# Two edge-sum tables per layer become one, with each set's scatters ordered behind the last

**Trace summary.** One profiled execution on the slowest core, in us unless ns is written; L12 is line 12 of the kernel. 1 busy time (PEld: TensorE's weight loads), 2 busy tenths in 40 slices (PEclk: granted clock), 3 DMA queues, 4 the chain that ended last, 5 costly groups with the idle time before them and its releaser, 6 DMA issues. The chain is left out here.

```text
span 7622.0 us, 132079 instructions
## 1 busy us (share of the span) xinstructions
PE 6580.8 (86%) x40274; PEld 4009.3 (53%) x40274; DVE 4170.6 (55%) x11340; ACT 2151.2 (28%) x3838; POOL 2645.1 (35%) x1770
## 2 busy tenths in 40 slices
PE   2549999999986599959999877689999989997999
PEld 0214444444432255534444455478888878886444
DVE  2645544454424345456666656556666656665655
ACT  0211111111111112111111344345554545553221
POOL 1750000000008500002222378666665757312432
PEclk8779999999998799979999999899999999998999
DMA  9673333322117867634555787755555464545664
GB/s 268 127 140 116 109 98 92 109 81 59 43 34 151 155 169 180 176 119 160 172 177 175 242 273 252 231 136 138 141 139 143 127 159 126 143 126 135 183 174 134
DMA packets 823418, 1126.32 MB, mean 148 GB/s; under 512 B 440093, under 2 KB 486053, under 8 KB 822630
## 3 DMA queue, kind: packets, MB, share of 16 engines
q1 hardware_dynamic: 597894, 762.01, 35.9%
q0 software_dynamic: 218176, 318.70, 16.2%
q10 hardware_dynamic: 7200, 44.13, 2.0%
HBM read 615.29 MB, written 508.47 MB: 147 GB/s over the span
## 5 line engine op out<-in xcount | busy, mean ns | idle before, releaser
L1999 DVE SCALAR_TENSOR_TENSOR c_S<-c_S,kg_total,c_sg 64x64 f32<-64x64 f32 x2560 | 717.1, 280 | 467.2 <-PE c_sg L1884 417.7
L1284 PE MATMUL e_proj<-e_w,e_feat 128*125 128x512 f32 x1920 | 825.9, 593 | 51.8 <-DMA e_feat<-h3T 51.8
L1284 PEld LDWEIGHTS e_proj<-e_w,e_feat 128*125 128x125 f32 x1920 | 360.9, 188 | 516.8 <-issue 516.8
L1648 POOL TENSOR_TENSOR kg_inverse<-kg_inverse,kg_tmp 128x480 f32<-128x480 f32 (+30 forms) x248 | 488.1, 1968 | 36.3 <-issue 15.2
L1646 POOL TENSOR_TENSOR kg_tmp<-kg_blocks,kg_inverse 128x480 f32<-128x480 f32 (+30 forms) x248 | 462.2, 1864 | 47.3 <-issue 42.7
L303 PE MATMUL a_total<-a_gath,a_eq 125*125 125x512 f32 x400 | 221.0, 718 | 280.7 <-ACT a_gath L321 280.7
L1306 POOL DMA_INDIRECT rows<-e_row,e_ix x160 | 227.5, 1422 | 644.8 <-DVEq L1355 335.7
L1896 PE MATMUL c_yb<-c_X,c_td 128*128 128x128 f32 x2560 | 341.1, 288 | 115.3 <-ACT c_td L1946 57.3
L1873 PE MATMUL c_us<-c_S,c_wq 128*128 128x128 f32 x2560 | 401.9, 292 | 7.2 <-DVE c_S L1999 1.3
L1896 PEld LDWEIGHTS c_yb<-c_X,c_td 128*128 128x128 f32 x2560 | 310.8, 198 | 145.3 <-issue 143.8
L540 PE MATMUL b_acc<-b_wdown,b_hid 128*125 128x512 f32 x800 | 373.1, 615 | 16.0 <-DVE b_x2n L706 16.0
(11 more groups left out here) (363 smaller groups left out, 12659.2 us busy)
## 6 DMA issues: line engine op xcount, KB each, us to landing
f_comp<-rows SPq DMA_DIRECT2D x160, 516.0 KB
c_comp<-rows SPq DMA_DIRECT2D x160, 516.0 KB
tables<-k_zero ACTq DMA_DIRECT2D x2, 21546.0 KB
tables<-k_zero POOLq DMA_DIRECT2D x42, 1024.0 KB, 6.7
bk<-f_pk SPq DMA_DIRECT2D x160, 256.0 KB
aq<-f_pq SPq DMA_DIRECT2D x160, 256.0 KB
c_X<-rows SPq DMA_DIRECT2D x160, 256.0 KB
c_qk<-aq SPq DMA_DIRECT2D x160, 256.0 KB
```

The lines of the kernel that those rows point to most:

```text
L1284: m = pe.matmul(proj[g % 2][j][:], feat[u][:, k, g * R:(g + 1) * R], wt[:, j, k, :], start=(k == 0), stop=(k == KC - 1))
L1648: eng.tensor_tensor(r[:, 0:m, h0:h1, m:32], r[:, 0:m, h0:h1, m:32], t, ALU.subtract)
L1999: mm = dve.scalar_tensor_tensor(S[1 - s][h, p, v, :], S[s][h, p, v, :], g.total[h, bass.ds(r * 8 + s * 4 + p, 1)], sg[h, s, p, :], ALU.mul ...
```

**Starting point.**

| what | value |
| --- | --- |
| time, median of 3 | 7633.9 us |
| profiled execution, own time | 7623.81 us |
| its span | 7622.0 us |
| PE, DVE, ACT, POOL busy | 86%, 55%, 28%, 35% |
| 0 to 100 us | PE 13.8 us busy, POOL 24.2, DMA 256 GB/s (share 0.88) |
| 100 to 200 us | PE 28.7 us busy, POOL 13.3, DMA 267 GB/s (share 0.98) |
| 200 to 400 us | PE 110.1 us busy, DVE 134.2, POOL 155.6, DMA share 0.72 |
| 530 to 550 us (first layer loads) | no engine busy, DMA 311 GB/s |
| 640 to 2400 us (mostly first layer) | PE 1679.4 us busy of 1760, DMA share 0.29 |
| 2400 to 2560 us (second aggregation) | PE 108.4 us busy, POOL 135.4, DMA share 0.78 |
| 2620 to 2640 us (second graph layer loads) | no engine busy, DMA 259 GB/s |
| 2760 to 3060 us (second graph layer) | PE busy throughout, DMA share 0.71 to 0.73 |

**Task.**

```python
edge_index = jnp.stack([src, dst])
deg = jnp.maximum(segment_sum(ones(dst.shape), dst, num_segments=10000), 1.0)
x = x + L0_gnn(layernorm(x), src, dst, deg, ...)   # segment_sum(feat[src], dst) / deg, two products
x = x + L0_ffn(layernorm(x), ...)                  # shared and routed experts
x = x + L1_gnn(layernorm(x), edge_index, ...)      # h + segment_sum(h[send], rec), two products
x = x + L1_ffn(layernorm(x), ...)                  # routed gated delta rule
```

**Patch.** Each layer has one table. The first aggregation zeroes one table, the first layer zeroes one for the second, and the layers that follow load one table and no longer add two. All sets scatter to the same table, and before its first scatter a set waits until all four scatters of the set ahead have landed (`added[1 - p]`). The order of scatters and gathers in GpSimd's program stays.

```diff
-                def add(q, p):
+                def add(q, p, earlier):
                     hold(pool, K, idx_ready, q + 1)
+                    if earlier is not None:
+                        hold(pool, K, added[1 - p], earlier * V4 * 16)
                     for v in reversed(range(V4)):
                         hold(pool, K, comb_ready, (q + 3) * V4 - v)
-                        pool.indirect_dma_start(tables[p], bass.IndirectOffsetOnAxis(ap=sidx[p][:, v:v + 1], axis=0),
+                        pool.indirect_dma_start(table, bass.IndirectOffsetOnAxis(ap=sidx[p][:, v:v + 1], axis=0),
                                                 comb[p][v][:], None, bounds_check=N + V4 * R - 1, oob_is_err=True,
                                                 compute_op=ALU.add).then_inc(added[p], 16)
...
-                    if first and b < 2:
-                        pool.wait_ge(zeroed[b], 16)
-                    add(b, b % 2)
+                    if first and b == 0:
+                        pool.wait_ge(zeroed, 16)
+                    add(b, b % 2, (b + 1) // 2 if b else None)
                     gather(1, b)
                 with pool.Fori(0, NB - 2) as i:
                     for b in range(AB):
-                        add(i * AB + AB + b, b % 2)
+                        add(i * AB + AB + b, b % 2, i * 2 + 2 + (b + 1) // 2)
                         gather(i + 2, b)
...
-                    for t in range(2):
-                        act.dma_start(tables[t].rearrange("(p t) w -> p (t w)", p=128).rearrange("p (n c) -> p n c", c=3 * W),
-                                      K.zero[:, 0:3 * W].unsqueeze(1).to_broadcast([128, NT // 384, 3 * W])).then_inc(zeroed[t], 16)
+                    act.dma_start(table.rearrange("(p t) w -> p (t w)", p=128).rearrange("p (n c) -> p n c", c=3 * W),
+                                  K.zero[:, 0:3 * W].unsqueeze(1).to_broadcast([128, NT // 384, 3 * W])).then_inc(zeroed, 16)
...
                 def load_agg(n, u):
-                    halves(sp, agg[u][:], trows[0][:, bass.ds(n * G, G), :], a_in[u])
-                    halves(sp, odd[u][:], trows[1][:, bass.ds(n * G, G), :], o_in[u])
+                    halves(sp, agg[u][:], trows[:, bass.ds(n * G, G), :], a_in[u])
...
-                    for t in range(2):
-                        pool.dma_start(ztabs[t][:, bass.ds(i * 4, 4), :], K.zero[:, 0:D].unsqueeze(1).to_broadcast([128, 4, D])).then_inc(z_out, 16)
+                    pool.dma_start(ztab[:, bass.ds(i * 4, 4), :], K.zero[:, 0:D].unsqueeze(1).to_broadcast([128, 4, D])).then_inc(z_out, 16)
...
                 def mean(u):
-                    dve.tensor_tensor(recip[:], agg[u][:, :, D], odd[u][:, :, D], ALU.add)
-                    dve.drain()
-                    dve.tensor_scalar(recip[:], recip[:], 1.0, None, ALU.max)
+                    dve.tensor_scalar(recip[:], agg[u][:, :, D], 1.0, None, ALU.max)
                     dve.drain()
                     dve.reciprocal(recip[:], recip[:])
                     dve.drain()
-                    for g in range(G):
-                        dve.tensor_tensor(agg[u][:, g, 0:D], agg[u][:, g, 0:D], odd[u][:, g, 0:D], ALU.add)
-                    dve.drain()
...
                 def take(i, u):
                     dve.wait_ge(a_in[u], (i + 1) * 32)
-                    dve.wait_ge(o_in[u], (i + 1) * 32)
-                    for g in range(G):
-                        dve.tensor_tensor(agg[u][:, g, :], agg[u][:, g, :], odd[u][:, g, :], ALU.add)
-                    dve.drain()
```

More of the change, by code:

```diff
@@ L140, in _, with aggregate @@
             pool.wait_ge(filled, 2)
-def aggregate(nc, K, tag, src, dst, dstrows, rows, tables, first):
+def aggregate(nc, K, tag, src, dst, dstrows, rows, table, first):
     W = D + 1 if first else D
@@ L166, in aggregate @@
         total = [[P.ps(f"total{p}{v}", [R, 512]) for v in range(V4)] for p in range(2)]
-        zeroed = P.sems("zeroed")
+        zeroed = P.sem("zeroed")
         src_in, col_in, row_in = P.sems("src_in", AB), P.sems("col_in", AB), P.sems("row_in", AB)
@@ L217, in _ @@
                     for b in range(AB):
-                        add(i * AB + AB + b, b % 2)
+                        add(i * AB + AB + b, b % 2, i * 2 + 2 + (b + 1) // 2)
                         gather(i + 2, b)
                 for b in range(AB):
-                    add((NB - 1) * AB + b, b % 2)
+                    add((NB - 1) * AB + b, b % 2, (NB - 1) * 2 + (b + 1) // 2)
                 for p in range(2):
@@ L353, in halves, with first_layer @@
     eng.dma_start(out[RS:R], in_[RS:R]).then_inc(sem, 16)
-def first_layer(nc, K, x, tables, w, x2, h2, tables1):
+def first_layer(nc, K, x, table, w, x2, h2, table1):
     with ExitStack() as ctx:
@@ L372, in first_layer @@
         xin = [P.sb(f"xin{u}", [R, G, D]) for u in range(2)]
-        agg, odd = ([P.sb(f"{n}{u}", [R, G, D + 1]) for u in range(2)] for n in ("agg", "odd"))
+        agg = [P.sb(f"agg{u}", [R, G, D + 1]) for u in range(2)]
         x1 = [P.sb(f"x1{u}", [R, G, D]) for u in range(2)]
@@ L390, in first_layer @@
         wld, wready, counted = P.sem("wld"), P.sem("wready"), P.sem("counted")
-        x_in, a_in, o_in = P.sems("x_in"), P.sems("a_in"), P.sems("o_in")
+        x_in, a_in = P.sems("x_in"), P.sems("a_in")
         xn_ready, an_ready, x_used = P.sem("xn_ready"), P.sem("an_ready"), P.sem("x_used")
@@ L403, in first_layer @@
         xrows = x.rearrange("(n r) d -> r n d", r=R)
-        trows = [t[0:N, :].rearrange("(n r) d -> r n d", r=R) for t in tables]
+        trows = table[0:N, :].rearrange("(n r) d -> r n d", r=R)
         x2rows = x2.rearrange("(n r) d -> r n d", r=R)
@@ L509, in _ @@
                 pool.tensor_tensor(bias1[:], bias1[:], bias2[:], ALU.add).then_inc(wready, 1)
-                ztabs = [t.rearrange("(p t) d -> p t d", p=128) for t in tables1]
+                ztab = table1.rearrange("(p t) d -> p t d", p=128)
                 ZT = NT // 128 // 4
@@ L513, in _ @@
                     hold(pool, K, tfull, i * (2 * KC) + 1)
-                    for t in range(2):
-                        pool.dma_start(ztabs[t][:, bass.ds(i * 4, 4), :], K.zero[:, 0:D].unsqueeze(1).to_broadcast([128, 4, D])).then_inc(z_out, 16)
-                pool.wait_ge(z_out, ZT * 2 * 16)
+                    pool.dma_start(ztab[:, bass.ds(i * 4, 4), :], K.zero[:, 0:D].unsqueeze(1).to_broadcast([128, 4, D])).then_inc(z_out, 16)
+                pool.wait_ge(z_out, ZT * 16)
             @block.tensor
@@ L713, in step @@
                         dve.wait_ge(a_in[v], (i + 1 + u) * 32)
-                        dve.wait_ge(o_in[v], (i + 1 + u) * 32)
                         mean(v)
@@ L783, in _ @@
                 dve.wait_ge(a_in[0], 32)
-                dve.wait_ge(o_in[0], 32)
                 mean(0)
@@ L789, with second_gnn @@
 NL = E4 + 2 * H
-def second_gnn(nc, K, h2, tables, x2, w, x3, h3T, logits):
+def second_gnn(nc, K, h2, table, x2, w, x3, h3T, logits):
     with ExitStack() as ctx:
@@ L804, in second_gnn @@
         xin = [P.sb(f"xin{u}", [R, G, D]) for u in range(2)]
-        agg, odd = ([P.sb(f"{n}{u}", [R, G, D]) for u in range(2)] for n in ("agg", "odd"))
+        agg = [P.sb(f"agg{u}", [R, G, D]) for u in range(2)]
         x3n, h3n = P.sb("x3n", [R, G, D]), P.sb("h3n", [R, G, D])
@@ L815, in second_gnn @@
         wld, wready = P.sem("wld"), P.sem("wready")
-        h_in, x_in, a_in, o_in = P.sems("h_in"), P.sems("x_in"), P.sems("a_in"), P.sems("o_in")
+        h_in, x_in, a_in = P.sems("h_in"), P.sems("x_in"), P.sems("a_in")
         s_ready, h3_ready, x3_free = P.sem("s_ready"), P.sem("h3_ready"), P.sem("x3_free")
@@ L2241, in scratch @@
         return nc.dram_tensor(name, list(shape), F32, kind="Internal").ap()
-    tables0 = [scratch(f"tables0{t}", (NT, D + 1)) for t in range(2)]
-    tables1 = [scratch(f"tables1{t}", (NT, D)) for t in range(2)]
+    table0, table1 = scratch("table0", (NT, D + 1)), scratch("table1", (NT, D))
     x2, h2, x3, h3T = scratch("x2", (N, D)), scratch("h2", (N, D)), scratch("x3", (N, D)), scratch("h3T", (NG, 128, KC * GR))
@@ L2252, in program @@
         constants(nc, K)
-        aggregate(nc, K, "a", a["src"], a["dst"], a["dstrows"], a["x"], tables0, True)
-        first_layer(nc, K, a["x"], tables0, a, x2, h2, tables1)
-        aggregate(nc, K, "n", a["src"], a["dst"], a["dstrows"], h2, tables1, False)
+        aggregate(nc, K, "a", a["src"], a["dst"], a["dstrows"], a["x"], table0, True)
+        first_layer(nc, K, a["x"], table0, a, x2, h2, table1)
+        aggregate(nc, K, "n", a["src"], a["dst"], a["dstrows"], h2, table1, False)
         weights, pos = K.pool.sb("weights", [R, 2, T]), K.pool.sb("pos", [R, 2, T], I32)
@@ L2260, in program @@
             beta, decay, logits = P.sb("beta", [R, T, H]), P.sb("decay", [R, T, H]), P.sb("logits", [R, T, NL])
-            second_gnn(nc, K, h2, tables1, x2, a, x3, h3T, logits)
+            second_gnn(nc, K, h2, table1, x2, a, x3, h3T, logits)
```

**Estimate beforehand.** GpSimd was taken to bound both aggregations and TensorE the layers behind them. The second aggregation's 54 us more and the first's 54 us less cancel, and both layers' 16 us saved lead to 7618 us, range 7582 to 7656.

**Effect.** About level: a run takes 0.23% more time than it did.

The kernel after takes 7646.18 us (median of 14 runs, 7638.66 to 7653.62); the kernel before, timed beside it, 7628.02 us (14 runs, 7618.9 to 7640.31). The ratio is 1.0023, 95% interval 1.0015 to 1.0032: 18 us slower, a quarter of a per cent. The range held it (7582 to 7656), the direction was wrong.

The account below looks back on a forecast made before the run.

Parts of the forecast that it names:

- where the wait bites: Every set of both aggregations: the gathers cover 6.5 us, the landing takes longer, so the next set's scatters must wait.
- what ends the standstill: First aggregation: set 1 no longer stands still for 73.9 us until the second table is zeroed at 200.4 us.
- with less of a backlog in the queue I take 8.3 us, and 0.3 for the wait itself: 17.7 us from set to set: Both aggregations: time from set to set with the new wait, 17.7 us, against 15.8 before in the second stage.
- The landing: Both aggregations: time from the end of a set's scatter issue until its last scatter has landed, taken as 8.3 us.
- GpSimd's restart: Both aggregations: the time for the wait itself before GpSimd's next scatter, taken as 0.3 us a set.
- the two cancel: Second aggregation 54 us more from slower sets, first aggregation 54 us less, as its standstill goes.
- small gains in the first layer's 5% of idle TensorE I put 16 us on both together: Both layers: less loading and adding at their starts, plus small gains in the first layer, 16 us saved together.
- The two starts: Start of either layer: one load of 1 MB less, 3 to 4 us, and VectorE's first adds, 2 to 3 us.
- The strongest way to the other side: Scatters to one table land no sooner than 9.5 us after issue: 18.9 us a set, 7667 us; no own chance.

**Why the prediction was wrong.**

**The outcome and its main cause.** The kernel became 18 us slower (ratio 1.0023, 1.0015 to 1.0032) because the wait for the landing of the set ahead costs 145 us, more than the 129 us that all the rest of the change saves. Both numbers are runs: with the wait alone added to the kernel before, 7760.9 us against 7616.4; with all of the change but the wait (odd sets scattered to a second table that nothing zeroes or reads), 7487.6 us. With the wait and two tables a set follows the last after 19.9 us, with one table after 20.0, so it is the order that costs and not the one table.

**Right: where the wait bites, and what ends the standstill.** The prediction said that GpSimd's four gathers, 6.5 us, don't cover the landing of the four scatters, and that the wait would therefore fall on every set of both aggregations, the last four too. It does: GpSimd idles 3 to 6 us a set, and about 10 us in the last sets, which have no gathers. It said that the second set of the first aggregation would no longer stand still for 73.9 us until a second table is zeroed; its first scatter comes at 136.2 us now instead of 200.4.

**Wrong, the decisive step: "with less of a backlog in the queue I take 8.3 us, and 0.3 for the wait itself: 17.7 us from set to set".** Measured are 20.0 us a set in the second aggregation and 19.3 in the first ((482.7 - 116.7) / 19). Two terms were too small, and by the second aggregation they make a set of 9.0 us of issue, 9.8 of landing and 1.2 of restart.

- The landing, by 1.5 us. Two were read off the trace of before, 8.2 and 9.3 us after the issue, and then rounded down to 8.3 in the hope of a shorter queue. Over 18 sets of that stage in that trace, taken where VectorE waits for it, the landing comes 7.2 to 10.6 us after the issue, 9.3 on the mean: two were too few for a number that counted 38 times, and that alone is 1.0 us. And it did not get shorter when sets were kept apart: 9.8 us on the mean with one table, 9.6 with two. With two scatters a set instead of four it is 8.2 us, so the backlog within a set is worth 1.6 us. The rest is no idle time either: in the last set, with no gathers around it, the DMA engines move about 660 of its 1024 KB behind the end of the issue.
- GpSimd's restart, by 0.9 us. The 0.3 us between two scatters is the gap of an engine that never waited. After a real wait GpSimd's next scatter begins 1.1 to 1.2 us after VectorE, which waits for the same landing, has gone on (2446.36 against 2445.17). The signal is not late: GpSimd's sequencer writes a register for this scatter at 2445.4, and the other 1.0 us passes between that and the scatter's start.

Together that is 2.3 us a set, 20.0 against 17.7: 98 us more in the second aggregation instead of 54, and 19 us less in the first instead of 54. That is 79 us, where the prediction let the two cancel. Of the 35 us in the first, 30 are slower sets and 6 a first scatter that came later, at 116.7 us instead of 111.1; in the experiments it came at 106.0 to 110.7, so this part is spread between executions.

**Wrong in the other direction: "small gains in the first layer's 5% of idle TensorE I put 16 us on both together".** The two layers gained 64 us: 47 in the first, and 17 in the second with all that follows. The prediction gave each start 5 to 7 us (one load less and VectorE's first adds) and the rest to small gains.

The steps of the first layer gained the most, 33 us. TensorE was busy for 1679 of 1760 us there, and the prediction read this as a stage that fewer adds and loads can't help. But its steps took 80 to 87 us before, 83.0 on the mean, and take 81.7 now, nearly always: VectorE's sum of the two tables stood ahead of the addition that empties TensorE's accumulators at the head of a step, and it began only when both loads had landed. TensorE's idle time until that addition was 16.0 us in all before and is 0.0 now. With four adds of the same size put back it is 5.0, and the layer takes 16.6 us more. VectorE's idle time at the point where it waits for the loads fell from 50.5 to 22.1 us, with the adds put back too. It was some 7 us in every second step, also 168 us after the last zeroing, and is 3 us now, so it is the load that is gone and not the halved zeroing.

The two starts gained 13 us each instead of 5 to 7. In the first layer 12.8 us come before ScalarE's first exponential. In the second, from the last scatter's start to the first transposition, it took 55.3 us and takes 41.7: 2.6 us of the difference are VectorE's adds, 9.3 lie between the issue of the first load and VectorE's first instruction, and 1.8 before that issue. The remaining 3.6 us behind the first transposition are no more than kernels with the same code there differ by between traces (3.9 us between the kernel before and the one with the wait added, 5.2 between the kernel after and the one without it).

**The sum.** The prediction was 16 us faster; the outcome is 18 us slower beside its own runs of before. The sets add 44 and 35 us that were not forecast, the layers take off 48 that were not: +31. From -16 that leads to +15, which is the difference of the two spans; the timed runs say +18. The time lay in the range because two errors stood against each other, not because the terms were good. The strongest way to the other side was named much as it came, a landing of 9.5 us and 18.9 us a set (7664 us by the prediction's 38 us for each microsecond of a set, not the 7667 that it gives), but put down to the one table, which has no part in it. The true sets are slower still, and the layers paid for the difference.

**What to carry to other kernels.**

- With an ordering wait a round takes issue + landing + restart, and what the engine can do meanwhile is hidden in it; the wait costs what that exceeds the old round by, here 20.0 against 15.8 us in the middle of the second aggregation. Before adding one, average the landing over many rounds at an engine that really waits for it, take the restart from a place where the engine had stopped, and multiply by the number of rounds. Here 3.8 us on the mean, times 38, ate the gain of a whole table.
- A stage that one engine fills to 95% can still gain from less work elsewhere: look whether its steps are even. Steps that swing from 80 to 87 us say that something at the head of a step comes late; here they settled at 81.7, and 19 steps took 33 us less.

**What was not expected of the hardware.**

- The landing that the profile gives for each scatter is not even: in one set of the kernel after it is 8.8, 8.7, 9.4 and 12.1 us from the issue's start, and in the last set but one, with no gathers behind it, 8.4, 8.5, 9.2 and 11.1. The median of all, 9.0 us, is not what a wait for the whole set sees. The four share one semaphore. The Trainium skill ("DMA: Bandwidth & Descriptors", the section on why a DMA increments its semaphore by 16) says that sixteen engines each add 1 when they are done, and that with two transfers in flight on one semaphore the count can be filled by the early engines of the later one. The first three could be such counts, filled early, but the rows don't tell this from four true landings in turn: in the last set but one some 344, 525, 796 and 1037 KB had moved at the four times, where one to four scatters are 256 to 1024 KB. No run here gave each scatter a semaphore of its own.
- The landing stays at 8.2 us after the issue with only two scatters a set. The same page of the Trainium skill (section on the anatomy of one DMA) puts the fixed cost of a transfer at about 2 us, mostly the receipt of the write. The measured landing of these accumulating scatters of 125 rows is four times that, and for most of it the DMA engines still move data (450 of 512 KB behind the end of the issue).
- Set apart in time, the scatters landed no sooner (9.8 us on the mean of 18 sets, 9.6 with two tables) than when they ran into each other's queue (9.3). Why is open.
